# Two triangle-convolution layers on 128x128x32: reordered token normalisation and POOL work, batched square roots, channel-paired gated products, filler matmuls

### Which function is being tuned?

```python
def layer(x):
    z = group_norm(x, G=32)                  # one channel per group: moments over all 128*128 positions
    zn = layer_norm(z) * ln_in_g + ln_in_b   # over the 32 channels of a token
    a = sigmoid(zn @ W_ag + b_ag) * (zn @ W_ap + b_ap)
    b = sigmoid(zn @ W_bg + b_bg) * (zn @ W_bp + b_bp)
    g = sigmoid(zn @ W_g + b_g)
    tri = einsum('...ikc,...jkc->...ijc', a, b)
    return x + g * ((layer_norm(tri) * ln_out_g + ln_out_b) @ W_z + b_z)
```

### Which lines change?

- Token normalisation: the roots and reciprocals of the eight steps are taken in four batches (step 0, step 1, steps 2 and 3, steps 4 to 7) instead of one by one. VectorE's order becomes: sums of squares of steps 2, 3, 4, then the product of step 2, then the sums of 5, 6, 7, then the products of 3 to 7 with the first gated product between 6 and 7. ScalarE's squares and high parts follow that order; five high parts (3 to 7) stand behind the table load, between the first gates.
- Projections: a group's two positions in a bank lie 256 columns apart instead of 160. The gated product runs over channel pairs, positions, and two channels inside; `ab` holds a pair of channels interleaved, so the einsum reads its operands with a step of two elements.
- POOL: both layers' weights are folded ahead of the loop; the gated biases of steps 6 and 7 come behind the additions of the einsum's banks instead of ahead.
- TensorE: in its waits for the moments, after the centring, before the projections and after the last banks of the einsum it multiplies constants (128x128 by 128 columns, fp32) into bank 1, where nothing reads the product.

```diff
--- before.py
+++ after.py
@@ -47,11 +47,10 @@
 B = BANK // N
 STEPS = M // B
 P1 = PG * B
+PJ_STEP = BANK // 2
 D_BUFS = 6
 NORM_DVE = 2
-NORM_LAG = 2
-STD_LAG = 1
-HIGH_LAG, HIGH_FIRST = 3, 5
+STD_BATCHES = ((0, 1), (1, 2), (2, 4), (4, 8))
 PAIRS = 2
 GP = 2 * PAIRS
@@ -68,6 +67,8 @@
 NEXT_LAG = 3
 RSTD_FIRST = 1
 RESULT_LAG = 2
+BIAS_FIRST = 6
+BUSY_GN = 3
 RESULT_POOL = ((2, 5), ())
@@ -97,6 +98,11 @@
 def dve_results(L, n):
     return STEPS * L + n - pool_results(L, n)
+def std_batch(k):
+    return sum(last <= k for _, last in STD_BATCHES)
 def last_group(k):
@@ -141,7 +147,7 @@
         hl = sb("hl", [N, N, 2, C], F16)
         zt = sb("zt", [N, N // 2, N], F16)
         sig = sb("sig", [N, N, GATES])
-        ab = sb("ab", [N, VALUES, N])
+        ab = sb("ab", [N, VALUES // 2, N, 2])
         gb = sb("gb", [N, 2, P1, C])
         tri = y[:, :].rearrange("j (i c) -> j i c", c=C)
@@ -176,6 +182,7 @@
         D_BANK = 2
         X_BANK = 6
         W_BANK = 3
+        BUSY_BANK = 1
@@ -335,18 +342,19 @@
             for L in range(LAYERS):
                 folding(L)
             pool.wait_ge(s_cst, 16)
-            folded(0)
+            for L in range(LAYERS):
+                folded(L)
             for L in range(LAYERS):
                 for k in range(NORM_DVE, STEPS):
                     group_norm(L, k)
-                if L + 1 < LAYERS:
-                    folded(L + 1)
                 for k in range(STEPS):
                     low_part(L, k)
-                for k in range(STEPS):
+                for k in range(BIAS_FIRST):
                     gated_bias(L, k)
                 for e in range(1, POOL_E):
                     add_banks(L, e)
+                for k in range(BIAS_FIRST, STEPS):
+                    gated_bias(L, k)
                 for k in range(STEPS):
                     gate_scale(L, k)
                     if k - RESULT_LAG in RESULT_POOL[L]:
@@ -379,6 +387,11 @@
             def pool_moments(L):
                 pe.wait_ge(s_mv, L + 1)
                 nc.tensor.matmul(ps[:, T_BANK, 0:3], pool_c, mv[:, :], start=True, stop=True).then_inc(s_pool, 1)
+            def keep_busy(matmuls):
+                for _ in range(matmuls):
+                    nc.tensor.matmul(ps[:, BUSY_BANK, 0:N], ident, center, start=True, stop=True)
             def centre(L, k):
                 if k < NORM_DVE:
@@ -403,8 +416,8 @@
                     pe.wait_ge(s_zn, STEPS * L + last + 1)
                 for i, p in enumerate(group_ps(g)[::2]):
                     for part in range(2):
-                        mm = nc.tensor.matmul(ps[:, pj_bank(g) + i, 0:2 * PROJ], zt[:, p // 2, :],
-                                              w_pair[:, L, part].rearrange("r b w -> r (b w)"),
+                        out_pair = ps[:, pj_bank(g) + i, :].rearrange("q (b w) -> q b w", b=2)[:, :, 0:PROJ]
+                        mm = nc.tensor.matmul(out_pair, zt[:, p // 2, :], w_pair[:, L, part],
                                               start=(part == 0), stop=(part == 1))
                 mm.then_inc(s_pj, 1)
@@ -413,7 +426,8 @@
                     pe.wait_ge(s_ab, GROUPS * (L + 1))
                 for i in range(CE):
                     c = CE * e + i
-                    mm = nc.tensor.matmul(ps[:, e, N * i:N * (i + 1)], ab[:, C + c, :], ab[:, c, :], start=True, stop=True)
+                    mm = nc.tensor.matmul(ps[:, e, N * i:N * (i + 1)], ab[:, (C + c) // 2, :, c % 2], ab[:, c // 2, :, c % 2],
+                                          start=True, stop=True)
                 mm.then_inc(s_tri, 1)
             def tri_to_channels(L, k):
@@ -444,17 +458,31 @@
             pe.wait_ge(s_cst, 16)
             pe.wait_ge(s_ident, 16)
             for L in range(LAYERS):
+                if L > 0:
+                    pe.wait_ge(s_u, STEPS * L)
+                for k in range(5, STEPS):
+                    pe.wait_ge(s_bn, STEPS * L + k)
+                    keep_busy(2 if k < 7 else 1)
                 pool_moments(L)
+                keep_busy(BUSY_GN)
                 if L == 0:
                     pe.wait_ge(s_wraw, LAYERS)
                     pe.wait_ge(s_ones, 2)
                 for k in range(STEPS):
                     centre(L, k)
+                keep_busy(5)
+                pe.wait_ge(s_ss, STEPS * L + 7)
+                keep_busy(3)
+                pe.wait_ge(s_ss, STEPS * L + 8)
+                keep_busy(2)
                 pe.wait_ge(s_w, 4 * (L + 1))
                 for g in range(GROUPS):
                     project(L, g)
                 for e in range(E_BANKS):
                     einsum(L, e)
+                for e in range(5, E_BANKS):
+                    pe.wait_ge(s_tri_sq, E_BANKS * L + e)
+                    keep_busy(3)
                 tri_to_channels(L, 0)
                 tri_to_channels(L, 1)
                 for k in range(STEPS):
@@ -491,9 +519,11 @@
                     act.wait_ge(s_ss, STEPS * L + k - 1)
                 nc.scalar.activation(sq[:, k % 2, :], ps[:, D_BANK + k % D_BUFS, :], ACT.Square).then_inc(s_sq, 1)
-            def token_std(L, k):
-                act.wait_ge(s_ss, STEPS * L + k + 1)
-                nc.scalar.activation(ss[:, 1, step_ps(k)], ss[:, 0, step_ps(k)], ACT.Sqrt, bias=eps[:, :],
+            def token_std(L, batch):
+                first, last = STD_BATCHES[batch]
+                act.wait_ge(s_ss, STEPS * L + last)
+                ps_of = slice(P1 * first, P1 * last)
+                nc.scalar.activation(ss[:, 1, ps_of], ss[:, 0, ps_of], ACT.Sqrt, bias=eps[:, :],
                                      scale=1.0 / C).then_inc(s_std, 1)
             def high_part(L, k):
@@ -503,9 +533,8 @@
             def gates(L, g):
                 act.wait_ge(s_pj, GROUPS * L + g + 1)
                 p = group_ps(g)
-                src = ps[:, pj_bank(g):pj_bank(g) + PAIRS, 0:2 * PROJ].rearrange("q n (b w) -> q n b w", b=2)
-                nc.scalar.activation(sig[:, p[0]:p[-1] + 1, :].rearrange("q (n b) w -> q n b w", b=2),
-                                     src[:, :, :, 0:GATES], ACT.Sigmoid).then_inc(s_sig, 1)
+                src = ps[:, pj_bank(g):pj_bank(g) + PAIRS, :].rearrange("q n (b w) -> q (n b) w", w=PJ_STEP)
+                nc.scalar.activation(sig[:, p[0]:p[-1] + 1, :], src[:, :, 0:GATES], ACT.Sigmoid).then_inc(s_sig, 1)
             def tri_bank(L, e):
                 act.wait_ge(s_tri, E_BANKS * L + e + 1)
@@ -532,20 +561,34 @@
                 folded_copy(L)
             for L in range(LAYERS):
                 gn_std(L)
-                for t in range(STEPS + STD_LAG):
-                    if t < STEPS:
-                        square(L, t)
-                    if 0 <= t - STD_LAG < STEPS:
-                        token_std(L, t - STD_LAG)
-                    if 0 <= t - HIGH_LAG < HIGH_FIRST:
-                        high_part(L, t - HIGH_LAG)
+                square(L, 0)
+                token_std(L, 0)
+                square(L, 1)
+                high_part(L, 0)
+                token_std(L, 1)
+                square(L, 2)
+                square(L, 3)
+                high_part(L, 1)
+                square(L, 4)
+                token_std(L, 2)
+                square(L, 5)
+                square(L, 6)
+                high_part(L, 2)
+                square(L, 7)
+                token_std(L, 3)
                 nc.scalar.activation(scratch[:, 2 * L + 1:2 * L + 2], eps[:, :], ACT.Sigmoid)
-                for k in range(min(HIGH_FIRST, STEPS + STD_LAG - HIGH_LAG), HIGH_FIRST):
-                    high_part(L, k)
-                for g in range(GROUPS):
-                    if HIGH_FIRST + g < STEPS:
-                        high_part(L, HIGH_FIRST + g)
+                gates(L, 0)
+                high_part(L, 3)
+                gates(L, 1)
+                high_part(L, 4)
+                gates(L, 2)
+                high_part(L, 5)
+                gates(L, 3)
+                high_part(L, 6)
+                gates(L, 4)
+                high_part(L, 7)
+                for g in range(5, GROUPS):
                     gates(L, g)
                 nc.scalar.activation(scratch[:, 2 * L + 2:2 * L + 3], eps[:, :], ACT.Sqrt)
@@ -599,12 +642,14 @@
                 nc.vector.tensor_reduce(ss[:, 0, step_ps(k)], sq[:, k % 2, :].rearrange("q (p c) -> q p c", c=C),
                                         AX.X, ALU.add).then_inc(s_ss, 1)
-            def token_rstd(L, k):
-                dve.wait_ge(s_std, STEPS * L + k + 1)
-                nc.vector.reciprocal(ss[:, 2, step_ps(k)], ss[:, 1, step_ps(k)]).then_inc(s_rstd, 1)
+            def token_rstd(L, batch):
+                first, last = STD_BATCHES[batch]
+                dve.wait_ge(s_std, len(STD_BATCHES) * L + batch + 1)
+                ps_of = slice(P1 * first, P1 * last)
+                nc.vector.reciprocal(ss[:, 2, ps_of], ss[:, 1, ps_of]).then_inc(s_rstd, 1)
             def layer_norm(L, k):
-                dve.wait_ge(s_rstd, STEPS * L + k + 1)
```

(39 more changed lines are left out.)

### What does the profiler show before the change?

The page is one execution under the profiler, slowest core; times in us unless marked ns, Lnnn a source line. Parts: engine busy times, 40 slices in busy tenths (PEclk is TensorE's granted clock), DMA queues, the critical chain, the costliest instruction groups (busy, mean ns, idle before and its releaser), DMA issues.

```text
span 151.3 us, 2282 instructions
## 1 busy us (share of the span) xinstructions
PE 110.2 (73%) x752; PEld 92.9 (61%) x752; DVE 122.0 (81%) x222; ACT 97.0 (64%) x184; POOL 110.2 (73%) x115
## 2 busy tenths in 40 slices
PE   0544994989996960999952699299999693399920
PEld 0424993447775950999941699146776692398920
DVE  0595289889996599969998449979999389997993
ACT  3010379989998999334651148998999899645300
POOL 4874978699999999048950844869999998607760
PEclk9999999699999999569999559869999999569996
DMA  5999005879000000000000000888300000000554
GB/s 123 354 353 356 3 0 120 187 161 95 0 0 6 0 0 0 0 0 4 0 0 0 0 0 4 139 194 186 38 0 2 4 0 0 0 4 0 203 188 164
DMA packets 20695, 10.93 MB, mean 72 GB/s; under 512 B 17323, under 2 KB 17579, under 8 KB 20684
## 3 DMA queue, kind: packets, MB, share of 16 engines
q1 hardware_dynamic: 20352, 10.49, 26.9%
q10 hardware_dynamic: 332, 0.30, 0.8%
HBM read 4.50 MB, written 2.10 MB: 44 GB/s over the span
## 4 chain that ended last, share of the span: by engine, by line
DVE 52%; ACT 18%; PE 13%; issue 7%; DMA 4%; POOL 3%; SPq 1%; DVEq 0%; POOLq 0%
DVE ab L618 20%; PE ps L392 7%; ACT y L512 7%; DVE ps L682 6%; DVE ss L599 5%; DVE bn L574 4%; DVE zn L608 4%; DMA xt<-in_xc 4%; DVE zt L622 3%; ACT zt L516 3%; POOL zn L324 2%; ACT sig L507 2%; DVE zt L631 2%; ACT hl L501 2%; PE ps L427 2%
## 5 line engine op out<-in xcount | busy, mean ns | idle before, releaser
L406 PE MATMUL ps<-w_pair,zt 128*128 128x320 f16 x256 | 39.2, 315 | 6.2 <-DMA zt<-hl 4.9
L406 PEld LDWEIGHTS ps<-w_pair,zt 128*128 128x128 f16 x256 | 25.5, 102 | 19.7 <-issue 8.8
L618 DVE TENSOR_TENSOR ab<-ps,sig 128x256 f32<-128x256 f32 x64 | 34.7, 610 | 2.0 <-ACT sig L507 1.9
L507 ACT ACTIVATE sig<-ps 128x384 f32<-128x384 f32 x64 | 30.7, 491 | 3.4 <-PE ps L406 0.8
L324 POOL TENSOR_TENSOR zn<-sig,zt 128x512 f32<-128x512 f32 x16 | 16.5, 1049 | 13.7 <-DVE zt L673 11.7
L291 POOL TENSOR_TENSOR hl<-zn,hl 128x496 f16<-128x496 f32 x16 | 17.9, 1132 | 8.5 <-ACT hl L501 8.5
L392 PE MATMUL ps<-cst,y 128*128 128x128 f32 x128 | 20.1, 334 | 3.4 <-DVE y L594 3.4
L392 PEld LDWEIGHTS ps<-cst,y 128*128 128x128 f32 x128 | 19.7, 248 | 3.5 <-issue 1.8
L622 DVE TENSOR_REDUCE zt<-zt 128x128 f32<-128x512 f32 x16 | 16.9, 1054 | 6.2 <-ACT zt L516 6.2
L308 POOL TENSOR_TENSOR xa<-xa,gb 128x512 f32<-128x512 f32 x16 | 20.4, 1275 | 1.3
L302 POOL TENSOR_TENSOR gb<-sig,b_out 128x512 f32<-128x512 f32 x16 | 20.4, 1278 | 0.0
(11 more groups left out here) (63 smaller groups left out, 151.0 us busy)
## 6 DMA issues: line engine op xcount, KB each, us to landing
xt<-in_xc SPq DMA_DIRECT2D x8, 256.0 KB, 5.5
xa<-in_x SPq DMA_DIRECT2D x8, 256.0 KB, 7.3
out<-xa SPq DMA_DIRECT2D x8, 256.0 KB, 2.0
zt<-hl SPq DMA_TRANSPOSE x16, 2.8
cst<-in_consts ACTq DMA_DIRECT2D x1, 131.0 KB, 4.8
raw<-in_weights ACTq DMA_DIRECT2D x1, 100.0 KB
cst<-in_consts ACTq DMA_DIRECT2D x1, 64.0 KB, 5.1
```

The source lines that it names most:

```text
L406: mm = nc.tensor.matmul(ps[:, pj_bank(g) + i, 0:2 * PROJ], zt[:, p // 2, :], w_pair[:, L, part].rearrange("r b w -> r (b w)"), start=(part ...
L507: nc.scalar.activation(sig[:, p[0]:p[-1] + 1, :].rearrange("q (n b) w -> q n b w", b=2), src[:, :, :, 0:GATES], ACT.Sigmoid).then_inc(s_si ...
L618: nc.vector.tensor_tensor(dst, src[:, :, :, GATES:PROJ], gate, ALU.mult).then_inc(s_ab, 1)
```

### How fast was the old version?

| what | value |
|---|---|
| median of 3 runs | 152.55 us (152.26 to 153.76) |
| the profiled execution | 153.11 us, span 151.3 us |
| PE / PEld busy | 110.2 us (73%) / 92.9 us (61%) |
| DVE busy | 122.0 us (81%) |
| ACT busy | 97.0 us (64%) |
| POOL busy | 110.2 us (73%) |
| chain of waits, share by engine | DVE 52%, ACT 18%, PE 13%, issue 7%, DMA 4%, POOL 3% |
| DVE gated product L618 | 64 instructions, 610 ns mean |
| ACT sigmoid L507 | 64 instructions, 491 ns mean |
| mean granted TensorE clock | 0.901 of full |

### What happened to the run time?

Run time went up by 0.81%.

The changed kernel takes 154.47 us (median of 20 runs, 153.25 to 155.93), the kernel before 153.19 us in as many runs beside it. The ratio is 1.0081, with a 95% interval of 1.0047 to 1.0115: slower by 0.8%. The profiled execution of the changed kernel took 155.02 us, its span is 153.2 us against 151.3 us before.

The account below looks back on a forecast made before the run. VectorE was taken to bound the kernel; 152.55 - 2 x (3.2 for normalisation + 0.3 for paired products + 0.1 for the einsum's moments) gave 145.35, forecast as 145.3 us, range 142.3 to 148.8.

Parts of the forecast that it names:

- POOL's two late biases move this rather than remove it, 0.1 us per layer: Einsum's moments: a 0.28 us addition takes 1.33 beside POOL, losing 1.05 us; the late biases were to win 0.1 us per layer.
- 3.2 us per layer: Token normalisation: the new VectorE order was to bring the last root near 24.1 instead of 27.2; 3.2 us per layer counted.
- Filler: Start of centring: a fast TensorE was to bring the first three steps some 2.5 us sooner, winning only about 0.5 us.
- Paired products: Gated products: faster products in pairs were to gain 0.3 us per layer before TensorE's pace of 0.56 us a group holds.
- The feared loss from short strides: Gated products: VectorE reading pairs at worse strides, 0.75 us a product, was to end at 159 us; chance of slower 0.04.

### Why was the prediction wrong?

**The measured outcome and its cause.** 145.3 us was forecast, 5% faster; the kernel is 0.8% slower. The main cause of its being slower is POOL's work beside VectorE's additions in the einsum's moments. There VectorE adds up the square sums of eight banks in seven additions of 128x128 elements from two SBUF tiles, each on the one before, and an addition that begins while a POOL instruction runs lasts to its end. The change puts the gated biases of steps 6 and 7, four POOL instructions of 1.3 us a layer, behind POOL's additions of banks. So POOL's bank additions start earlier (51.99 us for 53.57 in layer 0) and catch VectorE's first addition, and the late biases catch the sixth, which was free before:

| kernel | seven additions, layer 0, us | sum | last gated product to the root of the moments, layer 0 |
|---|---|---|---|
| before | 0.58 0.29 0.38 0.41 1.34 0.27 0.28 | 3.55 | 17.84 |
| changed | 1.35 0.38 0.41 0.40 1.14 1.15 0.28 | 5.11 | 19.52 |
| before, two biases late | 1.35 0.39 0.41 0.42 1.14 1.16 0.28 | 5.15 | 19.34 |
| changed, two late biases cut short | 1.34 0.39 0.41 0.40 0.28 0.28 0.28 | 3.38 | 17.77 |
| changed, biases in front again | 1.14 0.31 0.29 0.39 1.34 0.27 0.28 | 4.02 | 18.42 |

The additions give 1.56 us of the 1.68 us by which the stage grew in layer 0, and 1.60 of 1.81 us in layer 1. Moving the two biases, made alone in the kernel before, gave a ratio of 1.0164 (1.0106 to 1.0222). With the two biases shortened in the changed kernel the ratio fell from 1.0081 to 0.9874 (0.9792 to 0.9956), which takes work off POOL too. With the biases back in front it is 0.996 (0.992 to 1.000): the whole rest of the change, for which 7 us were forecast, is worth some 0.6 us.

The Trainium skill, "SBUF — State Buffer", section "SBUF: two separate sides", calls the port pair that VectorE and GpSimd share "an exclusive lock, not a bandwidth split", taken for a whole instruction by whichever starts first: a GpSimd operation, or a VectorE operation with two SBUF inputs where the GpSimd one reads SBUF. The traces agree: the additions end 0.14 to 0.16 us behind the end of POOL's instruction, and reductions with one input take 1.05 us beside POOL and 1.04 us without.

**The step that gave it the wrong sign: "POOL's two late biases move this rather than remove it, 0.1 us per layer".** The prediction read the right row, an addition of 0.28 us that took 1.33 beside POOL, and named POOL; but it took the number of such collisions to be conserved. What counts is how many additions of the chain begin early in a POOL instruction. Before, POOL went quiet at 60.56 us and one addition was over 1 us long; after, it runs until 64.25 us, and three are. The moments cost 1.7 to 1.8 us more a layer, for 0.1 us less forecast.

**The size of the normalisation, "3.2 us per layer", failed too, and by more.** In the profiled runs, the normalisation and the products together won 0.79 and 1.95 us in the two layers, for 3.5 each: 4.3 us missing, where the moments missed by 3.7 us. (Another 1.0 us was lost ahead of layer 0's group norm.) The count took VectorE as the only engine in the way of the last root. In the changed order ScalarE squares steps 4 and 7 only after a high part (the fp16 rounding of a normalised step) that itself waits for a product, and VectorE waits for that square (chain: product 0.70, high part 0.61, square 0.61, sum 0.69). The last root came 1.36 us earlier in layer 0 and 2.51 us earlier in layer 1, for 3.1; with the old order put back into the changed kernel it comes 0.60 us later in layer 0 and no later in layer 1: beside the filler the order brings little of this. Nor does that root set the end of the stretch: the fourth group of projections waits for the banks of the last step's product. Batching puts four products and a gated one behind the last root, where two stood, and that product ended 16.12 / 16.28 us behind the group norm before, 16.30 / 15.31 us in the changed kernel, and 15.35 / 13.74 us in the changed kernel with the old order. In time that kernel's ratio was 1.0101 (1.0060 to 1.0142), not to be told from 1.0081: order and batches won nothing that these runs can tell.

**Filler: the mechanism was right, the size wrong.** The prediction gave it 0.5 us a layer at the start of centring, and nothing further on. Without it the changed kernel's ratio rises to 1.0243 (1.0173 to 1.0314), about 2.5 us. In layer 1 the granted clock is then 0.50 in the first centrings and again from 102 to 106 us, in the first projections, where TensorE is already the pace: of the 2.95 us that the profiled run loses in layer 1 from the group norm to the last gated product, 0.91 us come ahead of the last root and 2.04 us behind it. In layer 0, for which the prediction booked the same gain, the granted clock of the first centrings was 1.00 in the kernel before, and the first square starts 2.78 us behind the group norm with filler for 2.77 us before. Filler is what keeps the changed kernel from 157 us. None stands in the last stage: there the changed kernel's granted clock is 0.50 from 142 to 146 us, eight records of the output projection take 2.04 us for 1.13 before, and the stage is 0.14 us longer.

**Paired products: right.** 0.3 us a layer were forecast, since TensorE's 0.55 us a group takes over. The product fell from 610 to 424 ns, and groups still come every 0.551 us, for 0.546 us before. With the products unpaired again the time rose by about 0.5%, intervals overlapping, and the stretch from the last root to the last product by 0.45 us a layer. The feared loss from short strides did not come.

**What stays open.** The changed kernel's profile reaches the group norm of layer 0 0.98 us later. One piece is seen: the small VectorE instruction that ends the moments takes 0.39 us for 0.22, until the end of a POOL instruction of the weight folding, and 0.24 to 0.79 us in the five further profiles with both weight foldings early; with the foldings of before it takes 0.22 us in two of two. Most of the rest is the wait for the last load, 0.92 us here and 0.37 to 1.31 us in others, which no run isolates. No run tells either how much the late end of the low parts (35.1 us for 32.9) costs by itself.

### What carries over to other kernels?

When an engine's work is moved, list what its neighbour runs at the new place: here four moved POOL instructions a layer, on which nothing waited, cost 2 to 3 us, because each short VectorE addition of two SBUF tiles that meets a POOL instruction lasts to its end. A dependent chain of such additions wants POOL quiet, whatever the order of POOL's own work would gain. And a count of instructions ahead of a mark is a lower bound for the engine counted; follow each of its inputs through the other engines' new order, and ask what else waits at the mark, before the difference is booked.

### What did the runs show of the hardware?

- A 128x128 addition from two SBUF tiles takes 0.28 us with POOL quiet. Beside POOL instructions of 1.27 to 1.33 us it ends 0.14 to 0.16 us behind POOL's end: 0.38 to 0.42 us where it begins late in one, 1.14 to 1.16 us where it begins 0.27 to 0.29 us behind its start, 1.35 us where it begins 0.09 us behind it (53.51 us and 53.42 us). A VectorE operation as small as 128x1 is held as well, 0.22 us to up to 0.79.
- Writing 256 elements in runs of eight fp32 with pair-wise reads took 424 ns; single elements at a step of 512 bytes took 610 ns. The einsum's matmuls read their operands at a step of two elements with no loss, 280 ns for 278 ns.
- Filler matmuls in pauses of a few microseconds kept the granted clock at 1.00 (2.4 GHz) where it was 0.50 (1.2 GHz) without them, in the first centrings and the first projections of layer 1; ten records of filler took 1.28 to 1.58 us of TensorE's idle time.
